# Scan stage of an eight-core block: exponents in two runs, copies of B between exponentials, full-height step weights, gate by exponential and logarithm

**Profiler page.** How to read it: one execution, slowest core, us unless ns; L and a number is a source line. 1 busy time by engine, 2 the same in 40 slices (tenths; PEclk the granted TensorE clock), 3 DMA queues, 4 the chain that set the end, 5 groups by cost and what they waited for, 6 DMA issues and landing times.

```text
span 122.2 us, 2206 instructions; the slowest of 8 cores (119.6 to 122.2 us)
## 1 busy us (share of the span) xinstructions
PE 110.2 (90%) x788; PEld 71.7 (59%) x792; DVE 67.8 (55%) x172; ACT 72.7 (59%) x158; POOL 42.6 (35%) x80
## 2 busy tenths in 40 slices
PE   6999958999739979799999999979989999999991
PEld 2546714326518959456667796645667664666880
DVE  0390499507198495568936511749988934543211
ACT  4635338027697798485978575348999852633220
POOL 8960076969649678500000000184642000000000
PEclk9997799955996799999999999999999999999999
DMA  3999999999999940000042430000000000000001
GB/s 111 178 282 285 314 331 324 346 299 312 352 327 314 310 187 5 0 0 0 0 129 86 150 145 11 0 3 5 0 0 5 0 5 0 3 0 0 0 3 43
DMA packets 5547, 14.86 MB, mean 122 GB/s; under 512 B 720, under 2 KB 2384, under 8 KB 5464
## 3 DMA queue, kind: packets, MB, share of 16 engines
q1 hardware_dynamic: 5536, 14.72, 37.8%
HBM read 14.20 MB, written 0.52 MB: 120 GB/s over the span
## 4 chain that ended last, share of the span: by engine, by line
PE 73%; ACT 10%; DVE 7%; POOL 4%; issue 3%; DVEq 0%
PE bank L1175 20%; PE bank L1197 10%; PE bank L1012 8%; PE bank L1068 4%; PE bank L1129 4%; ACT bank L559 3%; PE bank L1281 3%; PE bank L1048 3%; PE bank L1186 3%; PE bank L1083 2%; PE bank L1242 2%; POOL room L454 2%; PE bank L1073 2%; PE bank L1271 2%; PE bank L1232 1%
## 5 line engine op out<-in xcount | busy, mean ns | idle before, releaser
L1175 PE MATMUL bank<-w_gu,xnt 128*128 128x384 f32 (+4 forms) x80 | 25.4, 462 | 0.0
L1175 PEld LDWEIGHTS bank<-w_gu,xnt 128*128 128x128 f32 x80 | 14.6, 190 | 8.3 <-issue 1.2
L1012 PE MATMUL bank<-warm 128*128 128x512 bf16 x46 | 15.9, 446 | 1.4 <-DVE mean_of L718 1.2
L922 DVE SCALAR_TENSOR_TENSOR experts_room<-experts_room,weight,bank 128x176 f32<-128x176 f32 (+9 forms) x25 | 7.7, 358 | 12.9 <-ACT experts_room L622 12.9
L1197 PE MATMUL bank<-w_down,experts_room 128*128 128x256 f32 (+1 forms) x56 | 13.6, 381 | 0.0
L1129 PE MATMUL bank<-ident_f,room 128*128 128x128 f32 x64 | 9.9, 311 | 2.2 <-POOL room L454 2.1
L622 ACT ACTIVATE experts_room<-bank,rstd_m 128x384 f32<-128x384 f32 (+2 forms) x10 | 5.5, 555 | 10.5 <-PE bank L1175 10.5
L954 DVE TENSOR_REDUCE mx<-bank 128x2 f32<-128x512 f32 x16 | 9.9, 684 | 2.6 <-PE bank L1242 2.5
L1129 PEld LDWEIGHTS bank<-ident_f,room 128*128 128x128 f32 x64 | 9.1, 220 | 3.0 <-POOL room L454 3.0
L339 POOL TENSOR_TENSOR room<-room,q_tables 128x128 f32<-128x128 f32 x2 | 0.8, 430 | 28.5 <-ACT room L659 28.5
L1197 PEld LDWEIGHTS bank<-w_down,experts_room 128*128 128x128 f32 (+1 forms) x56 | 9.9, 190 | 1.3 <-issue 0.3
(11 more groups left out here) (206 smaller groups left out, 187.1 us busy)
## 6 DMA issues: line engine op xcount, KB each, us to landing
w_gu<-in_gu SPq DMA_DIRECT2D x6, 768.0 KB, 15.1
w_down<-in_down SPq DMA_DIRECT2D x8, 384.0 KB, 15.5
k_stack<-scratch SPq DMA_DIRECT2D x9, 128.0 KB
w_gu<-in_gu SPq DMA_DIRECT2D x1, 777.0 KB, 8.9
w_gu<-in_gu SPq DMA_DIRECT2D x1, 776.0 KB, 15.4
kvs<-in_kv SPq DMA_DIRECT2D x1, 514.0 KB, 6.2
w_down<-in_down SPq DMA_DIRECT2D x2, 256.0 KB, 17.7
w_gu<-in_gu SPq DMA_DIRECT2D x1, 512.0 KB, 16.1
```

The costliest lines, as they stand in the source:

```text
L1012: pe.matmul(spare[:, 0:FILL], warm[:, 0:P], warm[:, 0:FILL], start=True, stop=True)
L1175: last = pe.matmul(banks[c % 2][:, 0:cols.stop - cols.start], xnt[:, e, :], w[:, e, cols], start=(e == 0), stop=(e == 1))
```

**Timings so far.**

- Time, median of 3 runs: 124.36 us (124.15 to 126.43)
- Profiled execution, its own time: 123.98 us
- Span of the profiled core: 122.2 us (all cores 119.6 to 122.2)
- Busy, PE / PEld / DVE / ACT / POOL: 110.2 / 71.7 / 67.8 / 72.7 / 42.6 us
- Mean granted TensorE clock, by core: 0.942 to 0.957
- DMA: 14.86 MB, busy until about 45 us

**Reference program.**

```python
# layer 1, mixer (z is the layer-normed x; B, L, DI = 4, 256, 256; 16 states)
x = einsum('ed,bld->bel', in_proj_w, ctx)
u = silu(causal_conv4(x) + conv_b)
x_dbl = einsum('ke,bel->bkl', x_proj_w, u)          # dt_lo (8 rows), B (16), C (16)
delta = softplus(einsum('er,brl->bel', dt_proj_w, dt_lo) + dt_proj_b)
A = -exp(A_log)
def step(state, xs):
    dA = exp(d_t[..., None] * A)
    state = state * dA + (d_t * u_t)[..., None] * B_t[:, None, :]
    return state, einsum('ben,bn->be', state, C_t)
y = (scan(step) + D * u) * silu(z)
x = x + tanh(g) * y
# layer 2: experts (top 2 of 8, and a shared one); layer 3: attention; layer 4: experts
```

**Change tried.**

- The block that holds the step weights is zeroed on all 128 partitions, and the products of those weights (`w_lo` x `w_dt`, `b_dt` x `ones_row`) contract over 128 rows, of which 8 or 1 hold data. The load of the weights waits for the zeroing and stands behind that of `x_batch`; `kv` is loaded ahead of `mixer_w`. Some fillers around these products go, and the wait for `mixer_w` moves behind the step-size products.
- The second half's exponents run as blocks 0-1 and blocks 2-3, each run behind one wait, with a spread of B between them, and without a filler ahead of each block.
- ScalarE's second and third copy of B stand behind factors 5 and behind the first turn of the state; the C of VectorE's groups is spread before the first C of GpSimd.
- The gate silu(z) is made as z * exp(-ln(1 + exp(-z))): VectorE normalises z, ScalarE makes three passes ahead of the factors, GpSimd multiplies. The Silu at the end of the scan and the two table loads around it go.
- GpSimd computes the angles in two parts, one before B is split and one behind the products with B.

```diff
@@ -144,7 +144,7 @@
         a_col, a_neg = sb("a_col", [P, HALVES, NS]), sb("a_neg", [P, HALVES, NS])
         bc_own, bc_rest = sb("bc_own", [96, T]), sb("bc_rest", [64, T])
         bc3 = sb("bc3", [96, T], BF16)
-        ones_row = sb("ones_row", [1, L])
+        ones_row = sb("ones_row", [P, L])
         one = sb("one", [P, 1])
         GROUPS = NS // 2
         BY_DVE, RING = 2, 3
@@ -170,14 +170,14 @@
         b_wide = [experts_room[:, i * 512:(i + 1) * 512].rearrange("p (n l) -> p n l", n=4) for i in range(3)]
         c_wide = [experts_room[:, i * 512:(i + 1) * 512].rearrange("p (n l) -> p n l", n=4) for i in (3, 0, 1)]
         ang_room = sb("ang_room", [P, 3 * (L + FREQS)])
-        w_dt, w_lo, b_dt = ang_room[0:DR, 0:D], ang_room[0:DR, D:2 * D], ang_room[0:1, 2 * D:3 * D]
+        w_dt, w_lo, b_dt = (ang_room[:, i * D:(i + 1) * D] for i in range(3))
         diag_d = sb("diag_d", [P, HALVES, P])
         gate = sb("gate", [P, 4])
         z_stats = sb("z_stats", [P, HALVES, 6])
         z_mv = sb("z_mv", [P, HALVES, 2])
         z_scale = sb("z_scale", [P, HALVES])
         z_bias = sb("z_bias", [P, HALVES])
-        y_gate_t = sb("y_gate_t", [P, HALVES, T])
+        y_gate_t, z_exp = sb("y_gate_t", [P, HALVES, T]), sb("z_exp", [P, HALVES, T])
         y_gate = sb("y_gate", [P, D])
         y_gated = sb("y_gated", [P, D])
 
@@ -204,9 +204,9 @@
         ht = experts_room[:, 4 * CW:].rearrange("p (r i l) -> p r i l", r=2, i=KT)
 
 
-        turns, ang_part, ang_abs = (ang_room[:, i * (L + FREQS):(i + 1) * (L + FREQS)] for i in range(3))
         sin_t = sb("sin_t", [P, L + FREQS])
         cos_t = sb("cos_t", [P, L + FREQS])
+        turns, ang_part, ang_abs = sin_t, cos_t, ang_room[:, 0:L + FREQS]
         k_parts = sb("k_parts", [P, PARTS, 2, L], BF16)
         k_stack = sb("k_stack", [P, NH, L], BF16)
         warm = sb("warm", [P, 512], BF16)
@@ -364,12 +364,13 @@
         @block.sync
         def _(sp):
             sp.dma_start(firsts[:, :], first).then_inc(ld_first, 16)
+            sp.dma_start(x_rows[:, :, :], x_batch).then_inc(ld_rows, 16)
+            sp.wait_ge(dt_zero, 1)
             sp.dma_start(ang_room[0:DR, 0:3 * D], dt_w).then_inc(ld_dt, 16)
-            sp.dma_start(x_rows[:, :, :], x_batch).then_inc(ld_rows, 16)
             sp.dma_start(ident_f[:, :], consts).then_inc(ld_const, 16)
+            sp.dma_start(kvs[:, :], kv).then_inc(ld_kv, 16)
             sp.dma_start(mixers[:, :], mixer_w).then_inc(ld_mixer, 16)
             sp.dma_start(consts_b[:, :], consts_bf).then_inc(ld_const, 16)
-            sp.dma_start(kvs[:, :], kv).then_inc(ld_kv, 16)
             sp.dma_start(x_in[:, :], x_own).then_inc(ld_x, 16)
             sp.dma_start(w_q[:, :, :], wq).then_inc(ld_wq, 16)
             for k, gu, down in (("m0", gu0, down0), ("m1", gu1, down1)):
@@ -397,19 +398,21 @@
         @block.gpsimd
         def _(pool):
             ch = Chain(pool, pool_step)
+            def angles_less(part):
+                ch.behind()
+                ch.then(pool.tensor_scalar(ang_part[:, :], turns[:, :], -ROUND, part, ALU.add, ALU.mult))
+                ch.behind()
+                ch.then(pool.tensor_tensor(ang, ang, ang_part[:, :], ALU.subtract), ang_ready)
+
             def angles():
                 pool.wait_ge(ld_kv, 16)
                 ch.then(pool.tensor_scalar(ang[:, 0:L], ang[:, 0:L], freq_k, 1.0, ALU.mult, ALU.mult))
                 ch.then(pool.tensor_tensor(ang[:, L:], small_cols("pos_q"), small_cols("freq_q"), ALU.mult))
                 ch.behind()
                 ch.then(pool.tensor_scalar(turns[:, :], ang, 1.0 / (TWO_PI_HI + TWO_PI_LO), ROUND, ALU.mult, ALU.add))
-                for part in (TWO_PI_HI, TWO_PI_LO):
-                    ch.behind()
-                    ch.then(pool.tensor_scalar(ang_part[:, :], turns[:, :], -ROUND, part, ALU.add, ALU.mult))
-                    ch.behind()
-                    ch.then(pool.tensor_tensor(ang, ang, ang_part[:, :], ALU.subtract),
-                            ang_ready if part == TWO_PI_LO else None)
-
+                angles_less(TWO_PI_HI)
+
+            ch.then(pool.memset(ang_room[:, 0:3 * D], 0.0), dt_zero)
             ch.then(pool.memset(ones_row[:, :], 1.0), row_ones)
             ch.then(pool.memset(b_steps[:, :], 0.0), row_ones)
 
@@ -424,6 +427,7 @@
             for e in range(HALVES):
                 ch.then(pool.tensor_scalar(diag_d[:, e, :], ident_f[:, :], d_col[:, e:e + 1], 1.0, ALU.mult, ALU.mult),
                         diag_ready)
+            angles()
             pool.wait_ge(bc_copied, 1)
             ch.then(pool.tensor_copy(bc3[:, :], bc_own[:, :]))
             for rows in (64, 32):
@@ -444,8 +448,9 @@
                     dbu[:, 2 * g:2 * g + 2, :, :], du[:, :, :].unsqueeze(1).broadcast_to([P, 2, HALVES, T]),
                     b_wide[g // 2 - 1][:, g % 2 * 2:g % 2 * 2 + 2, :].unsqueeze(2).broadcast_to([P, 2, HALVES, T]), ALU.mult),
                     dbu_by_pool)
-                if g == BY_DVE + 1:
-                    angles()
+            pool.wait_ge(z_sigmoid, 1)
+            ch.then(pool.tensor_tensor(y_gate_t[:, :, :], x_rows[:, :, 0:T], z_exp[:, :, :], ALU.mult), ygate_ready)
+            angles_less(TWO_PI_LO)
             for g in range(GROUPS - BY_DVE):
                 pool.wait_ge(c_copied, g // 2 + 1)
                 pool.wait_ge(scan_done, g + 1)
@@ -520,6 +525,10 @@
                 act.wait_ge(conv_ready, e + 1)
                 ch.then(act.activation(u[:, e, :], conv[:, e, :], ACT.Silu), u_ready)
             act.preload_act_table_set(EXP_LN)
+            act.wait_ge(zstats_ready, HALVES)
+            ch.then(act.activation(z_scale[:, :], z_mv[:, :, 1], ACT.Ln, bias=eps))
+            ch.behind()
+            ch.then(act.activation(z_scale[:, :], z_scale[:, :], ACT.Exp, scale=-0.5), zscale_ready)
 
             def softplus_exp(own):
                 act.wait_ge(abs_ready, own + 1)
@@ -535,14 +544,17 @@
             act.wait_ge(bc_proj, 1)
             ch.then(act.activation(bc_own[:, :], BC_BANK[0:96, 0:T], ACT.Copy), bc_copied)
             softplus_ln(1)
-            act.wait_ge(zstats_ready, HALVES)
-            ch.then(act.activation(z_scale[:, :], z_mv[:, :, 1], ACT.Ln, bias=eps))
-            ch.behind()
-            ch.then(act.activation(z_scale[:, :], z_scale[:, :], ACT.Exp, scale=-0.5), zscale_ready)
             act.wait_ge(bc_proj, 2)
             act.wait_ge(row_ones, 2)
             ch.then(act.activation(b_steps[:, :].rearrange("p (i x) -> p i x", i=4)[:, :, 0:3 * BLOCK + 1:BLOCK],
                                    BT_BANK[:, 0:NS].rearrange("p (i j) -> p i j", i=4), ACT.Copy), bc_copied)
+            act.wait_ge(z_normed, HALVES)
+            ch.then(act.activation(z_exp[:, :, :], x_rows[:, :, 0:T], ACT.Exp, scale=-1.0))
+            ch.behind()
+            ch.then(act.activation(z_exp[:, :, :], z_exp[:, :, :], ACT.Ln, bias=1.0))
+            ch.behind()
+            ch.then(act.activation(z_exp[:, :, :], z_exp[:, :, :], ACT.Exp, scale=-1.0), z_sigmoid)
+
             def factors(i):
                 act.wait_ge(arg_ready, i + 1)
                 ch.then(act.activation(steps[:, :, i * BLOCK:(i + 1) * BLOCK],
@@ -564,7 +576,7 @@
                 ch.then(act.activation(b_wide[i], WIDE_BANK[:, :].rearrange("p (n l) -> p n l", n=4), ACT.Copy), b_copied)
 
             def widen_c(i):
-                act.wait_ge(c_ready, i + 2 if i else 1)
+                act.wait_ge(c_ready, i + 2)
                 if i:
                     act.wait_ge(dbu_by_pool, 2 * i)
                 ch.then(act.activation(c_wide[i], WIDE_BANK[:, :].rearrange("p (n l) -> p n l", n=4), ACT.Copy), c_copied)
@@ -576,9 +588,12 @@
             act.wait_ge(a_ready, 1)
             for i in range(8):
                 factors(i)
-                if i % 2 and i < 7:
-                    widen_b(i // 2)
+                if i == 1:
+                    widen_b(0)
+                if i == 5:
+                    widen_b(1)
             states_turn(0)
+            widen_b(2)
             act.wait_ge(first_zero, 1)
             act.wait_ge(delta_ready, 1)
             decays(0)
@@ -587,12 +602,6 @@
                 decays(g)
                 if g in (1, 2, 4):
                     widen_c(g // 2)
-            act.preload_act_table_set(SILU_SIN_TANH)
-            act.wait_ge(z_bias_ready, 1)
-            for e in range(HALVES):
-                ch.then(act.activation(y_gate_t[:, e, :], x_rows[:, e, 0:T], ACT.Silu, bias=z_bias[:, e:e + 1],
-                                       scale=z_scale[:, e:e + 1]), ygate_ready)
-            act.preload_act_table_set(EXP_LN)
             act.wait_ge(ygate_turned, 1)
             ch.then(act.activation(y_gate[:, :], Y_T[:, 0:D], ACT.Copy), ygate_copied)
 
@@ -623,7 +632,7 @@
                                                scale=rstd[k][:, :]), s["silu_ready"])
                     if k == "m0" and step == 0:
 
-                        act.wait_ge(ang_ready, 1)
```

(57 more changed lines are left out.)

**Estimate beforehand.** It took one long dependence, from step sizes to y, with TensorE on it nearly throughout, to bound the first 49 us; 1.4 + 4.2 + 0.7 = 6.3 us gave likeliest 118.0 us, range 115.2 to 121.6.

**Effect.** Change in run time: -3.5%.

| | before | after |
|---|---|---|
| Time, median | 124.49 us (124.15 to 126.43) | 120.09 us (119.81 to 120.46) |
| Ratio | 1 | 0.9649 (0.9631 to 0.9667) |
| Span of the profiled core | 122.2 us | 118.3 us |
| y gated on that core (the mixer's end) | 48.54 us | 44.64 us |

The kernel is 3.5% faster. In the two profiled executions (123.98 and 120.19 us) all of it comes out of the mixer: y is gated 3.9 us earlier on the slowest core, and its span is 3.9 us shorter. Some executions of a kernel are slower than the others by more than noise, as the one of 126.43 us; the ratios leave them out.

A forecast was written before the change was run, and what follows sets the result against it.

The forecast's parts named there:

- The second half's exponents in two runs: Mixer, second term: two runs take about 2 x 1.1 us and a copy's spread, both state products come earlier; 4.2 us.
- a part given back by GpSimd: Within the second term: GpSimd also does the gate's product and half of the angles between its later products, 1.9 us.
- The full-height weights: Step-size products, first term: a 3.8 us stretch at clock 0.56 comes near full clock, 1.7 us, of which 1.4 taken.
- strongest way to a slower kernel: State products, spreads, first outputs at half clock from fewer fillers; with later step weights, 5 us or more back, 123.5 us.
- The table loads at the end: End of the scan, third term: two ScalarE table loads of 1.28 us each go, ScalarE mostly behind others; 0.7 us.
- The gate's three passes: ScalarE before the exponents: the three passes of the gate fit its idle time there; no size given.
- other two terms: First term, step-size products nearer full clock, 1.4 us; third term, two table loads gone from the scan's end, 0.7 us.

**Why the forecast had the direction right and the size too large.**

The main cause of the gain is TensorE's new order of the second half's exponents, with ScalarE's copies of B around it. Put alone into the kernel before, it took 120.81 us, a ratio of 0.9695 (0.9673 to 0.9716), which is 3.8 of the 4.4 us; the whole change has 0.9649. Before the change, each block of 32 rows had a filler (a product whose result nobody reads) and a wait ahead of it, and the four came one behind the other from 20.07 to 26.25 us. In runs of two, the blocks overlap: at full clock a run takes 1.13 us, as long as one block alone (1.12 us), and both with the spread between them take 2.5 us. The first state products then follow 0.25 us behind the last exponents in place of 2.6, since one filler stands between them in place of two spreads and four fillers. The Trainium skill (TensorE: Matmul & The Clock Gate, "Why this matters for your kernels") states that products on fewer than 128 rows run at the same time when each stands on its own group of 32 partitions; by that page the trace agrees, with 1.13 us for two blocks and 1.14 us for four.

The forecast step by step:

- **The second half's exponents in two runs, forecast at 4.2 us: right in kind and nearly in size, 3.8 us by itself.** The rows that the forecast gave make 3.7 us (6.2 less two runs of 1.1 and a spread of 0.3); how the term came to 4.2, with a part given back by GpSimd, was not worked out. With the order alone the first scan starts 6.1 us earlier than before the change (27.90 for 34.02), but GpSimd's products with C only 3.8 us (31.55 for 35.39), since its angles stand between its products with B. So 6.1 us were won up to the scan, and GpSimd gave back 2.3.
- **The full-height weights, forecast to bring the step-size products to full clock, worth 1.4 us: the full clock came, the gain did not.** The products run at full clock on all eight cores (1.89 us); before the change they took 3.44 us on the slowest core, but four of the eight took 1.89 us already. With weights of 8 rows and 1 row in the changed kernel they also took 1.89 us on seven cores and 2.82 us on one, and the time was 0.9690 (0.9615 to 0.9766) of before, not distinguishable from 0.9649. So the height is at most a part of the cause. Above all the slowest core has 13.7 us of half clock before and after: the sum counted a stretch brought to full clock as a gain, though the half clock came back further on.
- **Where the half clock came back: named by the forecast as a risk, and left out of its sum.** As its strongest way to a slower kernel it said that fewer fillers let the clock fall earlier, over the state products and spreads, and take back 5 us or more. That came true in part, behind a gap of TensorE. The step-size products end at 10.85 us on the slowest core, but VectorE's softplus starts only at 12.20, as z_scale, the table load of ScalarE ahead of it and the normalisation of z stand first in the queues. The products for B end and their fillers run out at 12.7 us, and TensorE does nothing until 15.44; before the change that gap was 1.3 us. From about 16 to 26 us it runs at half clock: the exponents take 2.08 us a run in place of 1.13, the first state products 1.94 in place of 1.08. With 11 fillers more in the gap, all this ran at full clock and the kernel took 117.28 us, 2.8 us less. So in the new order the gap, and not the 32-row products, brought the half clock, and it cost twice the 1.4 us that full clock over the step-size products was to bring. The Trainium skill (the same page, "What's actually happening") says that the clock depends on how busy the engine has just been, activity releasing it and idle time bringing it down; the trace agrees here, with 1.00 in the filled stretch and 0.50 in the other. It does not agree everywhere: in the kernel before, the clock also fell while TensorE was fully busy, as the last part shows.
- **The table loads at the end, forecast at 0.7 us: no gain to be seen.** No run put them back alone; this is read from the traces. From GpSimd's first product with C to the gated y it took 13.15 us before and 13.3 after. The last wait is for TensorE's sums in both kernels; ScalarE's copy of the gate ended at 44.13 in the changed kernel, half a microsecond ahead of its reader, and before the change at 48.41, just ahead of its reader at 48.54:

```profile
48.03 0.38 ACT L597 ACTIVATE y_gate<-bank 128x256 f32<-128x256 f32 x1
...
48.54 0.42 DVE L834 TENSOR_TENSOR y_gated<-bank,y_gate 128x256 f32<-128x256 f32 x1 [1.16 <-PE bank L1129]
```

- **The gate's three passes fit into ScalarE's idle time, as forecast; its normalisation by VectorE has a price that the forecast did not count.** With the gate's work moved behind the factors, the first exponents came 3.7 us behind the step-size products in place of 4.6. What that is worth by itself no run shows, since the new place cost more: the kernel took 121.76 us, and with the gap filled as well it took 121.50 us, 4.2 us more than with the gap filled alone, as the copy of the state stood behind the passes and TensorE waited 3.5 us for it.

So the time fell into the stated range by the order alone. Of the other two terms, 2.1 us together, the runs show no gain clear of noise, and all of the change beside the order adds 0.6 us to it.

The parts don't add up. The order is worth 3.8 us in the kernel before and 7.2 us in the changed one (127.26 less 120.09), and the other parts without the order made the kernel 3.0 us slower (127.26 for 124.28): they lengthen TensorE's gap to 3.2 us, and the serial blocks behind it then cost 2.54 us each at half clock, where the first three had cost 1.37. About 3.5 us of the 7.2 stand without the clock: two cores with a mean granted clock of 1.00 had spans of 116.8 and 117.1 us with the old order, and two at 0.997 and 0.998 had 113.4 us with the new one and the gap filled.

What stays open: which part of the changed start (the height, the fillers in one run, the order of the loads) keeps the step-size products at full clock, and what the new gate and the new place of the angles are worth by themselves.

**What to carry to other kernels.**

A stretch that ran at half clock is not won by making it full; add up the half clock of the slowest core before and after, and look for the next gap ahead of TensorE's work. An earlier end of one stage lengthens the idle time to the next, and fillers sized for the old gap no longer cover it: here five fillers stood ahead of a gap of 1.3 us before, and of 2.7 us after. Idle time in an engine's queue is free only if nothing on the chain stands behind the work put there: three passes of 0.4 us, and their wait for a normalisation, in front of one copy of the state cost 4.2 us.

**What the runs showed of the hardware.**

- Being busy did not hold the clock up. In the kernel before, TensorE was fully busy from 20 to 24.1 us with single blocks of 32 rows and one filler each, and the clock fell at 24.1. The windows view of its slowest core:

```profile
20.00:22.00 2.00, 2.00 (x6) 0.68 (x5) 2.00 (x5) 0.87 (x2) 1.92 (x3) 1.00 0.99 341
22.00:24.10 2.10, 2.10 (x6) 0.48 (x4) 0.95 (x1) 0.00 (x0) 1.92 (x5) 1.00 0.99 350
24.10:27.00 2.90, 2.90 (x8) 1.05 (x8) 0.00 (x0) 0.17 (x1) 2.14 (x4) 0.52 0.96 304
```

  With the order alone, TensorE's work in that time was runs of two blocks, spreads and state products, and the clock was 1.00 from 17 to 28 us. No run separated the two kinds of work from their neighbours, so the cause is not shown.
- The clock splits the cores of one execution: in the profiled one of the changed kernel four cores had 0.956 and ended near 115.5 us, four had 0.942 and ended near 118 us, with the same program. With the gap filled all eight lay between 113.9 and 114.9 us.
- VectorE's small operation on 128 x 2 numbers with two operands in SBUF (z_bias, part of the normalisation of z) took 0.16 us on the slowest core of the changed kernel. Moved behind VectorE's products of the steps, with the gap filled, it took 1.14 us; it started at 21.69 us beside GpSimd's products with B, and ended at 22.83, as these ended at 22.81. The Trainium skill (GPSIMD Engine Reference, "8. Key points") states that GpSimd shares its SBUF interfaces with VectorE and contends with its instructions of two SBUF inputs, which agrees with these numbers.
